# A resident graph network on one core: layers ahead of the scan unrolled and woven over three batches, the transposed adjacency loaded

## What was changed

- The loops over pairs become straight code of 34 steps. In step `i`, layer 0 of batch `i`, layers 1 and 2 of batch `i-1`, and the last transposes and the store of batch `i-2` take turns on TensorE, and the other engines follow.
- The transposed adjacency comes from the host in the layout of the tile and is loaded, 1 MB a batch. The plain adjacency is loaded as before, for the row sums alone.
- The hidden products of a batch's four tiles alternate between the banks HP and G: four banks in place of two.
- A batch's `x` has three buffers. The scaled copy `xs` is made from the unnormalized tile in one operation, ahead of the normalized one; relu and residual are one operation over four tiles instead of four; the statistics of layers 1 and 2 are taken together. Most of VectorE's waits between its own operations go.
- Semaphores are kept by layer. The last step's transpose of the row sums moves into step 32. `gated_scan` is the same.

```diff
+        adjT = [sb(f"adjT{k}", [P, NT, N]) for k in range(2)]
+        dsave = [sb(f"dsave{k}", [P, NT, P]) for k in range(2)]
+        xa = [sb(f"xa{k}", [P, NT, D]) for k in range(3)]
+        xs = sb("xs", [P, NT, D])
+        agg = [sb(f"agg{k}", [P, DC, N]) for k in range(2)]
+        xT = sb("xT", [P, DC, N])
+        x3Tb = [sb(f"x3Tb{k}", [P, DC, N]) for k in range(2)]
         hb = [sb(f"hb{k}", [P, H]) for k in range(2)]
         hT = [sb(f"hT{k}", [P, HC, P]) for k in range(2)]
...
+            def load_adjT(b):
+                sp.dma_start(adjT[b % 2][:], adjT_in[b]).then_inc(ld_adjT[b % 2], 16)
...
+            for i in range(NB + 2):
+                first, later, last = stages(i)
+                if last:
+                    store(i - 2)
+                if i + 2 < NB:
+                    sp.wait_ge(rs_done, i + 1)
+                    load_adj(i + 2)
+                    sp.wait_ge(g_full[0], 2 * i + 2)
+                    sp.wait_ge(res_done, i + 1)
+                    load_x(i + 2)
+                if later and i + 1 < NB:
+                    sp.wait_ge(g_full[2], 2 * (i - 1) + 2)
+                    load_adjT(i + 1)
...
+            def from_step(sem_, v):
+                if v > 0:
+                    pe.wait_ge(sem_, v)
+            def aggregate(layer, b, src, c):
+                for m in range(NT):
+                    last = nc.tensor.matmul(G[c][:], src[:, m, c * P:c * P + P], adjT[b % 2][:, m, :],
+                                            start=(m == 0), stop=(m == NT - 1))
+                last.then_inc(g_full[layer], 1)
...
+            def aggregate1(b):
+                pe.wait_ge(dia_done[1], b + 1)
+                pe.wait_ge(xs_done, b + 1)
+                for c in range(DC):
+                    if b + 1 < NB:
+                        pe.wait_ge(g_evac[0], 2 * b + 2 + c + 1)
+                    else:
+                        pe.wait_ge(h_evac, 8 * b + 6 + c + 1)
+                    aggregate(1, b, xs, c)
...
+            def hidden(b, t):
+                if t == 0:
+                    pe.wait_ge(w_ld, 160)
+                    pe.wait_ge(g_evac[0], 2 * b + 2)
+                for q in range(2):
+                    if t == 0:
+                        from_step(h_evac, 8 * b - 4 + q + 1)
+                    elif t == 1:
+                        from_step(g_evac[1], 2 * (b - 1) + q + 1)
+                    elif t == 2:
+                        pe.wait_ge(h_evac, 8 * b + q + 1)
+                    else:
+                        pe.wait_ge(h_evac, 8 * b + 2 + q + 1)
+                        from_step(g_evac[2], 2 * (b - 1) + q + 1)
                     for c in range(DC):
...
+                        last = nc.tensor.matmul(hid[t][q][:], agg[0][:, c, t * P:t * P + P],
+                                                w1[:, c, q * 512:q * 512 + 512], start=(c == 0), stop=(c == DC - 1))
+                    last.then_inc(h_full, 1)
...
+            for i in range(NB + 2):
+                first, later, last = stages(i)
+                if first:
+                    aggregate0(i)
+                if last:
+                    pe.wait_ge(x_done[2], i - 1)
+                    features(("x3", i - 2), xa[(i - 2) % 3])
+                if later:
+                    aggregate1(i - 1)
+                if first:
+                    hidden(i, 0)
+                if later:
+                    out1(i - 1)
+                if first:
+                    hidden(i, 1)
+                    hidden_transposes(i, 0)
+                    hidden(i, 2)
+                    out0(i, 0)
+                    hidden_transposes(i, 1)
+                if later:
+                    pe.wait_ge(x_done[1], i)
+                    features(("x2", i - 1), xa[(i - 1) % 3])
+                    aggregate2(i - 1)
+                if first:
+                    hidden_transposes(i, 2)
+                    out0(i, 1)
+                    hidden(i, 3)
+                if later:
+                    out2(i - 1)
+                if first:
+                    hidden_transposes(i, 3)
+                    out0(i, 2)
+                    out0(i, 3)
...
+            def diag_eps(b):
+                k = b % 2
+                pool.wait_ge(ld_adjT[k], 16 * (b // 2 + 1))
+                step(nc.gpsimd.tensor_copy(dsave[k][:], diagonal(adjT[k], NT, N)))
+                nc.gpsimd.tensor_tensor(diagonal(adjT[k], NT, N), dsave[k][:],
+                                        eident[:].unsqueeze(1).to_broadcast([P, NT, P]), ALU.add).then_inc(dia_done[0], 1)
...
+            diag_eps(0)
+            for i in range(NB + 1):
+                first, later, _ = stages(i)
+                if later:
+                    norm(0, i - 1)
+                if first:
+                    diag_one(i)
+                    degree(i)
+                if later:
+                    diag_plain(i - 1)
+                if first:
+                    rms(i, 0)
+                    rms(i, 1)
+                if later:
+                    norm(1, i - 1)
+                if first:
+                    rms(i, 2)
+                    rms(i, 3)
+                if i + 1 < NB:
+                    diag_eps(i + 1)
+                if later:
+                    norm(2, i - 1)
...
+            def statistics(layer, b, ts):
+                for t in ts:
+                    step(nc.vector.bn_stats(stats[:, t, :], xa[b % 3][:, t, :]))
+                for k, t in enumerate(ts):
+                    settle(0 if k else len(ts) - 1)
+                    ins = nc.vector.bn_aggr(mv[layer][:, t, :], stats[:, t, :])
+                    if t < NT - 1:
+                        step(ins)
+                    else:
+                        ins.then_inc(mv_done[layer], 1)
...
+            def add_relu(layer, b):
+                dve.wait_ge(o_evac[layer], 4 * b + 4)
+                step(nc.vector.scalar_tensor_tensor(out=xa[b % 3][:], in0=tmp[:], scalar=0.0, in1=xa[b % 3][:],
+                                                    op0=ALU.max, op1=ALU.add))
...
+            for i in range(NB + 2):
+                first, later, last = stages(i)
+                c = i - 1
+                if later:
+                    add_out0(c, 3)
+                if last:
+                    normalize(2, i - 2)
+                if later:
+                    normalize(0, c)
+                if first:
+                    row_sums(i)
+                    residual0(i)
+                    hidden(i, 0)
+                if later:
+                    for t in range(NT):
+                        take_out(1, c, t)
+                if first:
+                    rms_scale(i, 0)
+                if later:
+                    add_relu(1, c)
+                if first:
+                    hidden(i, 1)
+                if later:
                     settle()
...
+                    statistics(1, c, range(NT))
+                if first:
+                    hidden(i, 2)
+                    rms_scale(i, 1)
+                if later:
+                    normalize(1, c)
+                if first:
+                    rms_scale(i, 2)
+                    add_out0(i, 0)
+                    add_out0(i, 1)
+                    hidden(i, 3)
+                if later:
+                    take_out(2, c, 0)
+                    take_out(2, c, 1)
+                if first:
+                    rms_scale(i, 3)
+                if later:
+                    take_out(2, c, 2)
+                    take_out(2, c, 3)
+                    add_relu(2, c)
                     settle()
...
+                    statistics(2, c, range(NT))
+                if first:
+                    add_out0(i, 2)
...
+    adjT = np.ascontiguousarray(adj.reshape(B, N, NT, P).transpose(0, 3, 2, 1))
+    return {"adj_T": adjT, "adj_cols": cols, "adj_pairs": np.ascontiguousarray(np.stack(pairs)), "adj_diag": diag}
```

More of the change, by code:

```diff
@@ L35, in graph_layers @@
     SUB = dinv.shape[2]
-    NBLK = N // BLK
-    PAIRS = NB // 2
     with ExitStack() as ctx:
@@ L76, in graph_layers @@
         sqj = sb("sqj", [P, H])
[L77 to L80, removed]
+        tmp = sb("tmp", [P, NT, D])
+        ss = sb("ss", [P, NT])
+        rr = sb("rr", [P, NT])
+        rr2 = sb("rr2", [P, NT])
         stats = sb("stats", [P, NT, 6])
[L82 to L86, removed]
+        mv = [sb(f"mv_l{k}", [P, NT, 2]) for k in range(3)]
+        ve = [sb(f"ve_l{k}", [P, NT]) for k in range(3)]
+        rstd = [sb(f"rstd_l{k}", [P, NT]) for k in range(3)]
+        sc = sb("sc", [P, NT])
+        rs1 = sb("rs1", [P, NT])
         dg = sb("dg", [P, 2, NT])
@@ L92, in graph_layers @@
         O = [ctx.enter_context(nc.psum_tensor(f"O{k}", [P, 512], F32)) for k in range(2)]
[L94 to L98, removed]
+        hid = (HP, G, HP, G)
+        w_ld, setup = sem("w_ld"), sem("setup")
+        ld_adj = [sem(f"ld_adj{k}") for k in range(2)]
+        ld_adjT = [sem(f"ld_adjT{k}") for k in range(2)]
@@ L99, in graph_layers @@
```

(235 more changed lines are left out.)

432 lines of the change are left out of this document (71 added, 361 removed).

## The program it belongs to

```python
agg = epsilon * x + einsum('bnm,bmd->bnd', adj, x)            # layer 0
h = silu(rmsnorm(agg @ W1 + b1) * rms_weight)                 # 256 -> 1024
x = layernorm(x + h @ W2 + b2)                                # 1024 -> 256
...
a = adj + eye(N); d = sum(a, -1) ** -0.5                      # layer 1
x = layernorm(x + relu((d * a * d) @ x @ W.T + b))
...
x = layernorm(x + relu(x @ Ws[:D] + (adj @ x) @ Ws[D:] + b))  # layer 2
...
x = layernorm(x + scan(x, adj))                               # layer 3, 512 steps
```

## The kernel as it stood

| | before |
|---|---|
| median of 3 runs | 4694.37 us (4693.1 to 4695.51) |
| profiled execution: its own time, its span | 4695.09 us, 4693.3 us |
| TensorE products, weight loads | 4176.4 us (89%), 3052.9 us (65%) |
| VectorE, ScalarE, GpSimd busy | 50%, 35%, 32% |
| instructions | 117480 |
| mean granted clock of TensorE | 0.969 of full |

### One profiled run, no edit

How to read it: one execution, slowest core, us unless ns; L and a number is a source line. 1 busy time by engine, 2 the same in 40 slices (tenths; PEclk the granted TensorE clock), 3 DMA queues, 4 the chain that set the end, 5 groups by cost and what they waited for, 6 DMA issues and landing times. The chain is left out here.

```text
span 4693.3 us, 117480 instructions
## 1 busy us (share of the span) xinstructions
PE 4176.4 (89%) x45025; PEld 3052.9 (65%) x45025; DVE 2336.4 (50%) x8878; ACT 1635.7 (35%) x4667; POOL 1493.6 (32%) x3044
## 2 busy tenths in 40 slices
PE   7989999899889998899875989899898989989896
PEld 4556565556556555556554777777777777777775
DVE  3444444544444444444441555555555555555555
ACT  2221222222222222122211554454545445454555
POOL 1111111111111111111111555545454554545455
PEclk9999999999999999999997999999999999999998
DMA  2111111101110111111116121121203012120211
GB/s 84 30 40 36 36 31 31 45 27 31 31 45 31 40 31 31 37 35 31 31 33 212 31 77 33 40 76 40 75 25 91 25 60 56 41 75 25 85 30 25
DMA packets 270842, 222.18 MB, mean 47 GB/s; under 512 B 170256, under 2 KB 230352, under 8 KB 269392
## 3 DMA queue, kind: packets, MB, share of 16 engines
q1 hardware_dynamic: 248400, 182.69, 13.3%
q0 software_dynamic: 5120, 16.78, 1.5%
q10 hardware_dynamic: 16896, 16.78, 1.1%
HBM read 165.58 MB, written 50.63 MB: 46 GB/s over the span
## 5 line engine op out<-in xcount | busy, mean ns | idle before, releaser
L239 PE MATMUL O<-w,hT 128*128 128x256 f32 x2048 | 466.1, 381 | 25.9 <-ACT hT L333 25.9
L239 PEld LDWEIGHTS O<-w,hT 128*128 128x128 f32 x2048 | 386.5, 190 | 125.6 <-issue 77.3
L222 PE MATMUL HP<-w,agg 128*128 128x512 f32 x1024 | 456.9, 594 | 12.1 <-ACT agg L338 12.1
L519 DVE TENSOR_TENSOR hb<-HP,b1r 128x512 f32<-128x512 f32 x256 | 176.8, 691 | 450.8 <-PE HP L222 450.8
L812 PE MATMUL A<-xz,wh_iou 128*64 128x64 f32 x4096 | 291.5, 234 | 100.5 <-DVE xz L1222 74.6
L338 ACT ACTIVATE agg<-G 128x512 f32<-128x512 f32 x192 | 114.7, 597 | 743.2 <-PE G L203 743.2
L812 PEld LDWEIGHTS A<-xz,wh_iou 128*64 128x64 f32 x4096 | 205.4, 136 | 239.3 <-DVE xz L1222 190.3
L1014 ACT ACTIVATE A<-A,bias 128x32 f32<-128x32 f32 x512 | 134.0, 262 | 631.5 <-PE A L812 631.5
L452 POOL TENSOR_SCALAR ve<-mv 128x4 f32<-128x4 f32 x96 | 21.9, 228 | 1017.8 <-DVE mv L553 1017.8
L222 PEld LDWEIGHTS HP<-w,agg 128*128 128x128 f32 x1024 | 187.0, 190 | 224.3 <-issue 222.8
L812 PE MATMUL Z<-xz,wh_iou 128*64 128x64 f32 x8192 | 326.6, 222 | 0.0
(11 more groups left out here) (137 smaller groups left out, 9010.2 us busy)
## 6 DMA issues: line engine op xcount, KB each, us to landing
adj_in<-in_adj SPq DMA_DIRECT2D x32, 1024.0 KB, 5.5
pairs<-pairs_dv SPq DMA_DIRECT2D x64, 448.0 KB
x_in<-in_x SPq DMA_DIRECT2D x32, 512.0 KB, 6.4
x<-xa SPq DMA_DIRECT2D x32, 512.0 KB, 3.0
state<-x ACTq DMA_DIRECT2D x32, 512.0 KB, 10.1
newrows<-in_adj_cols SPq DMA_DIRECT2D x32, 512.0 KB, 3.9
sel<-in_adj_cols SPq DMA_DIRECT2D x32, 512.0 KB, 3.7
out<-newrows POOLq DMA_DIRECT2D x64, 256.0 KB, 4.1
```

Source lines behind the costliest of these rows:

```text
L222: last = nc.tensor.matmul(HP[q][:], agg[s][:, c, t * P:t * P + P], w1[:, c, q * 512:q * 512 + 512], start=(c == 0), stop=(c == DC - 1))
L239: last = nc.tensor.matmul(O[t % 2][:, 0:D], lhsT, rhs, start=(k == 0), stop=(k == len(pairs) - 1))
L519: nc.vector.tensor_tensor(hb[t % 2][:, q * 512:q * 512 + 512], HP[q][:], b1r[:, q * 512:q * 512 + 512], ALU.add).then_inc(h_evac, 1)
```

## Timing with the edit

The edit saved 7.2% of the run time.

| | before | after |
|---|---|---|
| median of 4 runs | 4693.74 us (4691.66 to 4695.51) | 4355.52 us (4352.25 to 4357.04) |
| profiled execution: its own time, its span | 4695.09, 4693.3 us | 4357.04, 4355.2 us |
| start of the scan's first loads in the chain of waits | 2457.1 us | 2121.3 us |
| from there to the end | 2236.2 us | 2233.9 us |

The ratio is 0.9279, 95% interval 0.9263 to 0.9295: faster by 338 us, where 304 us were predicted; 4355.52 us lies inside the range. All but 2 us of it lies ahead of the scan.

A forecast was written before the change was run, and what follows sets the result against it. TensorE was taken to bound the layers ahead of the scan: 65.2 us a batch, 2086 us for 32, plus 60 us start and drain, 2146 against about 2450 before; 304 us go, scan unchanged: 4390 us, within 4345 to 4460.

The forecast's parts named there:

- What bounds the stage: Layers ahead of the scan: TensorE sets the pace, busy 548.12 of 600 us that hold four pairs of batches.
- The waits: TensorE's 51.9 us without work in 600 all go, another batch's products behind each wait; leftovers may cost 0.6 us a batch.
- The adjacency's transposes: TensorE loses the transposes of the adjacency, 23.0 us of the 600 that hold eight batches.
- The clock: Granted clock is low after TensorE's gaps; a clock that stays up may give back 1 us a batch.
- The sum as a whole: Eight batches: 600 - 51.9 - 23.0 = 525.1 us, 65.6 a batch; 65.2 with clock and leftover waits, 2086 us for 32.
- Start and drain: Start, first batch alone and drain of the last two, with nothing left to weave in: 60 us.
- Straight code with stalls: Rival: fetching straight code of 32 batches stalls, 10 us or more a batch, about 4720 us; slower given 0.04.
- Loading the adjacency as the main part: Rival from the follow-up experiments, not the forecast: loading the adjacency in the old order, written out, gives below 4450 us.

## Review

### Why the prediction was right, and where its sum was off

The time was forecast at 4390 us, within 4345 to 4460, and came out at 4355.52 us, against 4693.74 before.

The main cause is the new order on TensorE. Before, TensorE stood 155.1 us of every 1800, 6.5 us a batch, mostly while VectorE emptied output banks and normalized with nothing else in TensorE's queue; after, 9.6 us. With everything changed but the adjacency still transposed on TensorE, the kernel took 4417.69 us: 276 of the 338 us. With layer 2's transposes and aggregation put right behind layer 1's output products, and everything else as changed, it took 4690.88 us: one uncovered wait of 7.8 us a step costs as much as the whole gain.

The 276 us hold more than the order. Of its companions, two banks in place of four for the hidden products gave 4358.01 us, and VectorE's operations of layers 1 and 2 made small again 4361.28 us, each alone in the changed kernel; the loops written out gave 24 us in the old order. The scaled copy `xs`, made ahead of the normalized tile, was not put back in a run. From the trace of after it is not needed: `xs` is ready at 1040.65 us and TensorE turns to its aggregation at 1043.88; in the old order it would be ready about 1.3 us later, an estimate from the operation that stands behind it, the normalization of the four tiles, which takes 1.30 us from its start at 1040.57 to the next start.

**What bounds the stage.** That TensorE does was right. It is busy 596.6 us of 600 after, and neither 27 us more of VectorE work in 1800 us nor two banks fewer moved the time clearly, as the two runs above show.

**The waits.** The forecast took all idle time of TensorE off, for another batch's products would stand behind each wait, and allowed 0.6 us a batch for leftovers. Right: 0.34 us a step is left.

**The adjacency's transposes.** Counted as 2.87 us a batch, from their busy time of before. That term was too large. They had stood partly in slow-clock spells; at full clock the starts of transposes lie 109 ns apart, 1.74 us a batch, and put back into the new order they cost 62.2 us, 1.94 us a batch. The trace gives 273 ns as the duration of one and shows that this is not the price: the next one starts 109 ns later.

**The clock.** The clock that stays up was counted as 1 us a batch. This is the term that was off most: about 3.7 us were there. A pair took 151.8 us before (its second row sum starts at 175.03 us in the second pair and at 2299.9 in the last, 14 pairs later), 75.9 a batch and not 75, and a step takes 64.3 after: 11.6 us less. Filled waits are 6.2 of it and transposes at full clock 1.7. The other 3.7 us are work that ran slower before. By busy times from 200 to 2000 us, 2.9 of them lie in the groups behind the two long waits, and 0.35 in the products around the short waits for ScalarE. The largest, before and after:

```profile
L239 PE MATMUL O<-wg,agg 128*128 128x256 f32 x384 | 117.3, 455 | 68.4 <-DVE tmp L538 59.2 <-ACT agg L338 9.2
```

```profile
L284 PE MATMUL O<-wg,agg 128*128 128x256 f32 x448 | 101.3, 379 | 0.0
```

From 1027 to 1033 us of before, right behind the first long wait, the granted clock is 0.50. In this pair the products behind the two long waits took 6 us longer than the same products do after; it is one of the slower pairs, which alternate with others 2 us shorter. The changed kernel with one wait left open shows the clock by itself: behind each wait of 7.8 us the same work took 2.8 us longer, at a granted clock of 0.72 over 10 us that were busy throughout. From 200 to 2000 us of after, where TensorE waits 9.6 us in all and at most 0.3 at a time, the granted clock is 1.00.

**The sum as a whole.** It came close in part by luck, since its errors offset each other. In us a batch, it started 0.9 too low (75 for 75.9) and took 1.1 too much for the transposes, against 2.7 too little for the clock and 0.3 too little for waits. That leaves the 0.9 us by which 65.2 lies above the measured 64.3, 29 of the 34 us between forecast and time.

**Start and drain.** Set at 60 us, to the end of TensorE's work of the stage. That work ends at 2115.0 us, and 32 steps of 64.29 are 2057.3, so 57.7 us. To the start of the scan's loads, at 2121.3 us, it is 64 us, where before, with 16 pairs of 151.8, it was 28. The drain holds waits that nothing covers, 2.5, 6.9 and 7.0 us for normalized tiles in the last two steps.

**Straight code with stalls.** The forecast's rival was that straight code had to be fetched with stalls and would eat the gain. It did not: the kernel before with its loops written out took 4669.35 us, 24 us less than with them. The forecast gave straight code no worth. Of the 1.5 us a pair, 0.3 are shorter waits and 1.2 shorter spells of half clock behind the same two long waits; the changed kernel has no such waits in its steady part, so these 24 us are hardly a separate part of its gain.

**Loading the adjacency as the main part.** It is not. In the old order, written out, it brought 153 us (4669.35 to 4516.74 us), where besides the transposes the wait of 3.8 us a pair for the normalized tile went, covered by an aggregation that took the freed place; in the new order, where that wait is covered anyhow, it is worth 62 us.

Open stays where the last 0.5 of the 3.7 us lie, and why the clock stays low for longer with the loops, in every other pair, than without.

### What to carry to other kernels

Where one engine is nine tenths busy (TensorE here: 548 of 600 us) and the rest is a few waits of 4 us, look for independent work of another item to put into its queue ahead of each wait; on TensorE add to the wait the slower work behind it, here 2.8 us for one of 7.8 us. Price work that you remove by the spacing of its starts in an undisturbed stretch, not by its busy time next to gaps. A part's worth depends on the order around it: removing the same transposes gave 153 us in one order, where it let a wait be covered too, and 62 in the other.

### What the runs showed of the hardware that was not expected

- Writing out the hardware loops, 16 rounds of about 150 us on five engines, made the kernel 24 us faster (0.9946, 0.9929 to 0.9962), though hardly by the branches: named waits fell by 4.0 us in 12 pairs, and work behind the two long waits by 14, with an aggregation that lasts 7.03 us in every pair instead of 8.3 in every other one.
- In after, a float32 transpose of 128x128 lasts 273 ns by the profile and the next starts 109 ns later. A float32 product of 128x256 is recorded as two instructions, 216 ns apart (16 of them, eight products, in 3.45 us), so it costs 432 ns.
- The granted clock rose while TensorE did nothing but transposes. In the kernel before with its loops written out, behind the wait that ends at 1075.28 us, only float32 transposes run up to 1080.49; the clock is 0.50 up to 1080.0 us and 1.00 from 1080.25 on.
- 34 MB more of loads left TensorE's waits as they were: with them the DMA share is 0.20 and TensorE waits 9.6 us of 1800, without them, the adjacency transposed on TensorE in the new order, 0.15 and 9.2 us.
